# Two recurrent layers: the second layer eight slots behind, its preparation inside the first slots, and another order of TensorE's slot

## What was changed

The second layer runs 8 slots behind instead of 7. Which slots hold whose input lots, and which parity of slots rounds whose pieces, is exchanged. TensorE's slot is first layer, lot, second layer (low and high), lot. The upper bound of weights and state is taken from sums of squares on ScalarE instead of maxima on VectorE. The second layer's scales and weight cuts (in quarters) are made within slots 0 to 5. The last rounding of the first inputs moves, in part, to VectorE, the first layer's second chunk of inputs is cut within slot 0, and TensorE runs its warming matmuls in two places.

```diff
-LAG = 7
+LAG = 8
-SLOTS0, SLOTS1 = (0, 3), (1, 2)
+SLOTS0, SLOTS1 = (0, 1), (2, 3)
+W_PARTS, W_PIECES = 2, 4
+SUM1, TURN1, SPREAD1, TAKE1 = 0, 0, 1, 2
...
         def piece_of(at):
-            if at % 2:
+            if at % 2 == 0:
                 chunk = at // CHUNK[0] + 2
                 return (0, chunk * CHUNK[0] // PIECE + at % CHUNK[0] // PIECE) if chunk < N0 else None
-            return (1, at // 2 - 1) if 2 <= at <= T else None
+            return (1, (at - 3) // 2) if 3 <= at <= T + 1 else None
...
# TensorE, ahead of the slots
-            turn_peaks(0)
+            turn_squares(0)
             spread_early(0)
+            keep_warm(WARM)
             turn_x_peak()
+            keep_warm(WARM)
             spread_set(0)
-            keep_warm(WARM)
...
             pe.wait_ge(w_lo_made[0][W_REC], W_PARTS)
-            turn_peaks(1)
-            spread_early(1)
-            spread_set(1)
             for at, t, u, lots in slots():
                 if t is not None:
                     first_product(t)
+                input_products(lots[0])
                 if u is not None:
...
                     pe.wait_ge(hi_made[1], nth_state(1, u - 1))
                     product_lo(1, u, range(K), range(K))
-                input_products(lots[0])
                 if u is not None:
                     pe.wait_ge(lo_made[1], nth_state(1, u - 1))
                     product_hi(1, u, range(K), range(K)).then_inc(rec_done[1], 1)
                 input_products(lots[1])
+                if at == TURN1:
+                    turn_squares(1)
+                if at == SPREAD1:
+                    spread_early(1)
+                    spread_set(1)
...
# ScalarE
+            def sum_squares(layer, which, n, src, count):
...
+                nc.scalar.activation(squares[:, :size].rearrange("p (k n) -> p k n", k=src.shape[1]), src, ACT.Square,
+                                     accum_out=square_parts[layer][:, which, n:n + 1]).then_inc(square_part_made[layer], 1)
...
+            for n in range(W_PARTS):
+                sum_squares(0, COND, n, h_init[:, of(HALVES[n])], n)
+            for which in (W_IN, W_REC):
+                for n in range(W_PARTS):
+                    sum_weight_squares(0, which, n)
             act.wait_ge(early_made[0], 1)
             for n in range(W_PARTS):
-                round_w(0, W_IN, n, early[0][:, W_IN:W_IN + 1])
+                round_w(0, W_IN, n, early[0][:, W_IN:W_IN + 1], W_PARTS)
+            sum_weight_squares(1, W_IN, 0)
             load_scales(0)
-            round_first(0)
...
             round_first(1)
-            act.wait_ge(early_made[1], 1)
-            for n in range(W_PARTS):
-                round_w(1, W_IN, n, early[1][:, W_IN:W_IN + 1])
-            load_scales(1)
-            for n in range(W_PARTS):
-                round_w(1, W_REC, n, scales[1][:, C_REC:C_REC + 1])
+            sum_weight_squares(1, W_IN, 1)
+            sum_weight_squares(1, W_REC, 0)
             for at, t, u, lots in slots():
...
+                if at == SUM1:
+                    sum_weight_squares(1, W_REC, 1)
+                if at == TAKE1:
+                    act.wait_ge(early_made[1], 1)
+                    load_scales(1)
+                if TAKE1 <= at < TAKE1 + W_PIECES:
+                    for n in range(2):
+                        which, piece = divmod(2 * (at - TAKE1) + n, W_PIECES)
+                        round_w(1, which, piece, scales[1][:, C_REC:C_REC + 1] if which else early[1][:, W_IN:W_IN + 1],
+                                W_PIECES)
                 if u is not None:
                     act.wait_ge(z_made[1], u + 1)
...
# VectorE
-            for which in (W_IN, W_REC):
-                for n in range(W_PARTS):
-                    find_peak_part(0, which, n)
+            sum_parts_of_squares(0)
             find_early(0)
+            take_early(0)
+            for n in range(len(X_ENDS) - 1):
+                if 3 <= n < 3 + W_PARTS:
+                    cut_w(0, W_IN, n - 3, early[0][:, W_IN:W_IN + 1], W_PARTS)
+                find_x_peak_part(n)
+            find_x_cap()
+            find_scales(0)
...
+            take_scales(0)
+            dve.wait_ge(scales_made[0], 1)
+            round_first(0)
+            cut_first(0)
+            fill_scale_row(0)
...
             first_state(0)
-            first_state(1)
+            for n in range(W_PARTS):
+                cut_w(0, W_REC, n, scales[0][:, C_REC:C_REC + 1], W_PARTS)
+            dve.wait_ge(warmed, 2)
+            for half in range(2):
+                nc.vector.memset(gate[half], 0.0).then_inc(gate_cleared, 1)
...
-            cut_first(1)
-            for which in (W_IN, W_REC):
-                for n in range(W_PARTS):
-                    find_peak_part(1, which, n)
-            find_early(1)
-            find_scales(1)
-            dve.wait_ge(scales_made[1], 1)
-            fill_scale_row(1)
-            for n in range(W_PARTS):
-                cut_w(1, W_IN, n, early[1][:, W_IN:W_IN + 1])
-            for n in range(W_PARTS):
-                cut_w(1, W_REC, n, scales[1][:, C_REC:C_REC + 1])
             for at, t, u, lots in slots():
...
                 if t is not None and t < T - 1:
                     cut_h(0, t)
+                if at == 0:
+                    cut_first(1)
+                    first_state(1)
+                if at == TURN1:
+                    sum_parts_of_squares(1)
+                if at == SPREAD1:
+                    find_early(1)
+                    find_scales(1)
+                if at == TAKE1:
+                    take_early(1)
+                    take_scales(1)
+                    dve.wait_ge(scales_made[1], 1)
+                    fill_scale_row(1)
+                if TAKE1 <= at < TAKE1 + W_PIECES:
+                    for n in range(2):
+                        which, n = divmod(2 * (at - TAKE1) + n, W_PIECES)
+                        cut_w(1, which, n, scales[1][:, C_REC:C_REC + 1] if which else early[1][:, W_IN:W_IN + 1], W_PIECES)
                 piece = piece_of(at)
```

More of the change, by code:

```diff
@@ L20 @@
 CHUNK = (8, 4)
-LAG = 7
+LAG = 8
 PIECE = 2
-SLOTS0, SLOTS1 = (0, 3), (1, 2)
+SLOTS0, SLOTS1 = (0, 1), (2, 3)
 MANTISSA, BIAS = 23, 127
+ROOT = 64
 TOP, MOST = 14, 30
+EARLY = 2.0 * BIAS + TOP - ROOT
 STATE = 2.0 ** TOP
-W_PARTS = 2
+W_PARTS, W_PIECES = 2, 4
+SUM1, TURN1, SPREAD1, TAKE1 = 0, 0, 1, 2
 W_IN, W_REC, COND = range(3)
@@ L42, in cond_recurrences @@
     N0, N1 = T // CHUNK[0], T // CHUNK[1]
-    assert T % CHUNK[0] == 0 and x.shape[0] == P and K == 4 and LAG % 4 == 3
+    assert T % CHUNK[0] == 0 and x.shape[0] == P and K == 4 and LAG % 4 == 0
     HALVES = (range(K // 2), range(K // 2, K))
@@ L86, in cond_recurrences @@
         ones_wide = sb("ones_wide", [P, P])
-        peak_parts = per_layer(sb, "peak_parts", [P, 3, W_PARTS])
-        peak = per_layer(sb, "peak", [P, 3])
+        squares = sb("squares", [P, K * K * P // W_PARTS], BF16)
+        square_parts = per_layer(sb, "square_parts", [P, 3, W_PARTS])
+        square_sum = per_layer(sb, "square_sum", [P, 3])
         top = per_layer(sb, "top", [1, 3])
@@ L128, in cond_recurrences @@
                  for par in range(2)] for half in range(2)]
-        acc1 = [bank(f"acc1_{par}")[:, :].rearrange("p (n g t b) -> p n g t b", n=2, g=K, b=B) for par in range(2)]
+        acc1_bank = [bank(f"acc1_{par}") for par in range(2)]
+        acc1 = [a[:, :].rearrange("p (n g t b) -> p n g t b", n=2, g=K, b=B) for a in acc1_bank]
         gate_bank = [bank(f"gate{half}") for half in range(2)]
         gate = [a[:, :2 * K // 2 * B].rearrange("p (k b two) -> p k b two", k=K // 2, two=2) for a in gate_bank]
-        peak_row = gate_bank[0][0:1, P:4 * P].rearrange("p (n q) -> p n q", n=3)
-        spread = gate_bank[0][:, P - 4:P]
+        spare = [gate_bank[0], acc1_bank[1]]
+        top_row = [a[0:1, P:4 * P].rearrange("p (n q) -> p n q", n=3) for a in spare]
+        early_spread, spread = [a[:, P - 3:P] for a in spare], [a[:, P - 7:P - 3] for a in spare]
         warm_out = gate_bank[1][:, :]
@@ L142, in cond_recurrences @@
         b_step, scale_row_made = per_layer(sem, "b_step"), per_layer(sem, "scale_row_made")
-        peak_part_made, peak_made, peak_turned, early_step, early_sent, early_made = (
-            per_layer(sem, n) for n in ("peak_part_made", "peak_made", "peak_turned", "early_step", "early_sent", "early_made"))
+        square_part_made, square_made, squares_turned, early_step, early_sent, early_made = (
+            per_layer(sem, n) for n in ("square_part_made", "square_made", "squares_turned", "early_step", "early_sent",
+                                        "early_made"))
         offset_made, set_step, set_sent, scales_made = (
@@ L158, in cond_recurrences, with w_part @@
         x1_made, out_made, stored = sem("x1_made"), sem("out_made"), sem("stored")
-        def w_part(a, n):
-            return a[:, n * K // W_PARTS:(n + 1) * K // W_PARTS]
+        def w_part(a, n, parts=W_PARTS):
```

(141 more changed lines are left out.)

11 lines of the change are left out of this document (6 added, 5 removed).

## The program it belongs to

```python
# layer 0 (W = [Wh, Wz]):
gate = sigmoid(h @ Wh.T + z_t @ Wz.T + b)
h    = tanh(h * (1 - alpha) + gate * z_t)
x = x + layer0(cond_1024, x)          # all steps
# layer 1:
h = tanh(x_t @ Wx + b + h @ Wh)
x = x + layer1(x, cond_1024)          # all steps
```

## Baseline

| | |
|---|---|
| time, median of 3 runs | 403.3 us (403.12 to 403.88) |
| profiled execution: time / span of the slowest core | 402.47 us / 400.4 us |
| busy: PE / DVE / ACT / POOL | 326.3 / 274.6 / 224.4 / 127.2 us |
| mean granted TensorE clock of the cores | 0.937 to 0.951 |

### Profiler output for the unedited kernel

One profiled execution on the slowest core, in us unless ns is written; L12 is line 12 of the kernel. 1 busy time (PEld: TensorE's weight loads), 2 busy tenths in 40 slices (PEclk: granted clock), 3 DMA queues, 4 the chain that ended last, 5 costly groups with the idle time before them and its releaser, 6 DMA issues.

```text
span 400.4 us, 23064 instructions; the slowest of 8 cores (398.1 to 400.4 us)
## 1 busy us (share of the span) xinstructions
PE 326.3 (81%) x9942; PEld 305.7 (76%) x9942; DVE 274.6 (69%) x1235; ACT 224.4 (56%) x1153; POOL 127.2 (32%) x348
## 2 busy tenths in 40 slices
PE   0104437999999999999999999999999999999874
PEld 0001225899999899998999999989999999899863
DVE  3596885677777777776777777777777777666632
ACT  1012154566666666666666666666666666566631
POOL 2490002233333333333333333333333333332311
PEclk9999855799999999999999999999999999998886
DMA  7990000000000000000000000000000000000000
GB/s 203 299 316 25 0 2 2 4 5 29 6 30 3 32 5 31 4 29 6 24 12 18 16 14 22 8 27 4 31 5 31 4 30 5 30 4 31 4 29 26
DMA packets 5297, 14.09 MB, mean 35 GB/s; under 512 B 838, under 2 KB 1094, under 8 KB 5196
## 3 DMA queue, kind: packets, MB, share of 16 engines
q1 hardware_dynamic: 4896, 12.59, 9.7%
q10 hardware_dynamic: 300, 0.05, 0.1%
HBM read 8.44 MB, written 4.19 MB: 32 GB/s over the span
## 4 chain that ended last, share of the span: by engine, by line
PE 36%; DVE 22%; ACT 16%; POOL 12%; issue 9%; DMA 3%; ACTq 0%; SPq 0%; POOLq 0%; DVEq 0%
PE acc L276 15%; PE acc L286 13%; POOL x L715 7%; ACT h L418 6%; POOL x_leaked L683 5%; DVE arg L582 5%; ACT x_parts L370 5%; DVE z L569 4%; PE acc L259 4%; DVE h_parts L590 3%; ACT gate L412 3%; DMA w_rec<-wh 3%; ACT h_parts L423 2%; DVE x_peak_parts L493 2%; PE acc L261 2%
## 5 line engine op out<-in xcount | busy, mean ns | idle before, releaser
L276 PE MATMUL acc<-h_parts,w_lo_rec 128*128 128x16 f16 x4096 | 159.7, 170 | 23.0 <-ACT h_parts L423 17.2
L276 PEld LDWEIGHTS acc<-h_parts,w_lo_rec 128*128 128x128 f16 x4096 | 131.3, 96 | 36.1 <-ACT h_parts L423 29.1
L286 PE MATMUL acc<-h_parts,w_hi_rec 128*128 128x32 f16 x4096 | 155.7, 177 | 0.7 <-DVE h_parts L590 0.5
L569 DVE TENSOR_REDUCE z<-acc 128x32 f32<-128x64 f32 (+1 forms) x381 | 94.0, 247 | 59.5 <-PE acc L286 36.3
L286 PEld LDWEIGHTS acc<-h_parts,w_hi_rec 128*128 128x128 f16 x4096 | 132.8, 96 | 1.8 <-DVE h_parts L590 0.9
L259 PE MATMUL acc<-x_parts,w_hi_in 128*128 128x128 f16 (+1 forms) x768 | 120.4, 243 | 0.0
L683 POOL TENSOR_TENSOR x_leaked<-h,leak 128x64 f32<-128x64 f32 x127 | 42.3, 333 | 243.4 <-DVE h_parts L590 243.4
L261 PE MATMUL acc<-x_parts,w_lo_in 128*128 128x64 f16 (+1 forms) x768 | 110.6, 206 | 0.0
L590 DVE SCALAR_TENSOR_TENSOR h_parts<-h,h_parts 128x32 f16<-128x32 f32 (+1 forms) x381 | 70.3, 210 | 19.9 <-ACT h_parts L423 15.8
L582 DVE TENSOR_TENSOR_SCAN arg<-gate,x_leaked 128x64 f32<-128x64 f32 x256 | 59.7, 273 | 25.4 <-ACT gate L412 25.1
L259 PEld LDWEIGHTS acc<-x_parts,w_hi_in 128*128 128x128 f16 x768 | 72.2, 100 | 2.5 <-issue 0.3
(11 more groups left out here) (77 smaller groups left out, 161.5 us busy)
## 6 DMA issues: line engine op xcount, KB each, us to landing
out<-outs SPq DMA_DIRECT2D x15, 256.0 KB, 2.4
x_in<-x SPq DMA_DIRECT2D x7, 512.0 KB, 14.8
w_rec<-wh SPq DMA_DIRECT2D x4, 512.0 KB, 14.9
w_in<-wz SPq DMA_DIRECT2D x2, 512.0 KB, 5.8
w_in<-wx SPq DMA_DIRECT2D x2, 512.0 KB, 18.5
x_in<-x SPq DMA_DIRECT2D x2, 256.0 KB, 16.5
out<-outs SPq DMA_DIRECT2D x1, 192.0 KB, 1.9
b_rows<-b ACTq DMA_DIRECT2D x6, 2.0 KB
```

Source lines behind the costliest of these rows:

```text
L276: mm = nc.tensor.matmul(acc[:, 0, at, :], w_lo[layer][W_REC][:, k, g * P:(g + 1) * P], h_parts[layer][:, k, 0, :], start=first and step == ...
L286: mm = nc.tensor.matmul(acc[:, :, at, :], w_hi[layer][W_REC][:, k, g * P:(g + 1) * P], h_parts[layer][:, k, :, :], start=False, stop=k == ...
L569: nc.vector.tensor_reduce(z[layer][:, of(ks), :], acc(chunk), AXIS.X, ALU.add).then_inc(z_made[layer], 1)
```

## A guess before measuring

The prediction took TensorE as nearly saturated mid-kernel, with alternate slots lengthened by waits for ScalarE. It summed 403.3 − 17 (full slots) − 5 (preparation) − 2 (first states) + 2 (extra slot) = 381 us, said 382, range 374 to 393.

## Measured

New time over old: 0.9715, so faster.

| | before | after |
|---|---|---|
| time, median | 403.59 us (403.12 to 404.02, 4 runs) | 392.01 us (391.58 to 392.67, 4 runs) |
| ratio, 95% interval | | 0.9715 (0.9696 to 0.9734) |
| profiled execution: time / span of the slowest core | 402.47 / 400.4 us | 392.67 / 390.9 us |
| busy: PE / DVE / ACT / POOL | 326.3 / 274.6 / 224.4 / 127.2 us | 334.0 / 274.5 / 245.2 / 129.3 us |
| mean granted TensorE clock of the cores | 0.937 to 0.951 | 0.912 to 0.938 |

The account below looks back on a forecast made before the run.

Parts of the forecast that it names:

- A full slot of 2.38 us instead of 2.52, a gain of 17 us: Middle of the kernel: moved second-layer pieces end ScalarE's wait for GpSimd's sum; slots take about 2.38 us, gaining 17 us.
- TensorE's new order gives the second layer's state more time: TensorE's slot: a lot ahead of the second layer's low product gives its state more time; no separate size given.
- 14.1 us of preparation leave the start and cost 9 us inside the slots, a gain of 5, and 2 more from moving the first states: Start: second-layer preparation, 14.1 us alone, costs 9 in the first six slots; first states behind x maxima give perhaps 2.
- The 9 us: First six slots: estimated cost of second-layer preparation there, with two cuts of 2.39 us and small steps holding VectorE.
- the moved first states: Start: moving the first states behind the x maxima was to give perhaps 2 us.
- The extra slot at the end costs 2 us: End of the kernel: the extra slot was to cost about 2 us.
- The way to the other side: ScalarE's second-layer chain tail becomes every slot's wait, preparation costs over 14.1 us, extra slot 2: about 407 us; slower 0.05.
- Both large terms: Full slots at about 2.38 us, gaining 17 us, and preparation moved from the start into the slots, gaining 5.

## Looking back

### Why the prediction was right in direction and too large

The main cause of the measured gain is the one forecast. Before, in every other slot, ScalarE had to round a piece (two steps) of the second layer's input as soon as GpSimd had summed it, and the first layer's gate stood behind that rounding. The change gives the sum a slot more. With the roundings of the pieces and the lots of input products alone put back into their old slots the kernel took 403.3 us, as before (403.0 beside it), and 31.4 us of waits for that sum were back; with them moved it takes 392.0.

**A full slot of 2.38 us instead of 2.52, a gain of 17 us.** The mechanism was right, the term too large: the slot came to 2.44 us and the gain to 11.7. The step that failed was to count only the waits for GpSimd that the change takes away, and not where GpSimd's work lands. With a lag of 8 instead of 7 both residual additions of GpSimd fall into the same slot, and the second starts together with VectorE's cut of the second layer's state, which then takes 0.52 instead of 0.21 us. TensorE's product that needs the cut starts 0.14 us late, and the first layer's scan, next on VectorE, 0.31; which of the two lengthens the slot was not separated. With that addition held until after the cut, and nothing else changed, the kernel took 382.0 us, 10.0 less; two slots in the middle took 2.32 and 2.34 us and the mean full slot 2.36. So the 2.38 that I had allowed was within reach.

This is a rule of the Trainium skill too, on its page "SBUF — State Buffer", section "Who interferes with whom": a VectorE instruction with two inputs in SBUF contends with a GpSimd instruction that reads SBUF, and the one that was issued second is blocked. The traces agree that the cut is held up (0.52 against 0.21 us), though not for the addition's whole 0.45 us on top of its own 0.21; and they agree for the scan, which has one of its two inputs in PSUM and takes 0.49 us a pair with the same addition beside its second half or without.

**TensorE's new order gives the second layer's state more time.** True in the program, worth nothing that the runs resolve: with the old order put back the kernel took 392.25 us.

**14.1 us of preparation leave the start and cost 9 us inside the slots, a gain of 5, and 2 more from moving the first states.** This term failed altogether. Slot 0 started 14.5 us earlier, and slots 0 to 8 took 14.9 us longer. With the whole preparation put ahead of the slots the kernel took 385.7 us, 6.3 less than with it inside, so the placing was a loss of 6.3 us and not a gain of 5. Between these two kernels, placing it inside took 10.1 us off the start, not 14.1, and put 16.7 us into slots 0 to 8, not 9.

The step that failed was to price the work by its durations ahead of the slots. The 9 us held VectorE's cuts of the weights at 4.8 (twice the 2.39 that I read) and small steps for the rest. In the trace the cuts took 7.35 us in the chain that sets the slots, as four pairs of 1.77, 2.54, 1.46 and 1.58; and ahead of each pair stood a rounding on ScalarE, 2.6 us in all, for which the sum had no term. Nor did it ask what runs beside the work in its new place: GpSimd's split of the second layer's bias was moved into the same slots by the same change, and stood beside the first two pairs. With that split alone put ahead the kernel took 387.6 us, 4.4 less, and these pairs took 1.41 and 1.58. Of the 4.4, 2.7 us are shown in slots 1 to 3, on all cores, in VectorE's operations beside the split; the slowest cores of the two executions also differ in slot 0, by 0.9 us, at granted clocks of 0.50 and 1.00. What the rest of the 16.7 us is made of stays open.

In the kernel with the preparation ahead, slot 0 still came 4.4 us earlier than in the kernel before; how much of that is the moved first states (2 in the forecast) and how much the sums of squares in place of maxima was not separated.

**The extra slot at the end costs 2 us.** Measured 1.8 between the two profiled executions; the five other runs with the lag of 8 give 1.0 to 2.4.

**The way to the other side** was named as the second layer's chain on ScalarE becoming a new wait in every slot, and preparation costing more inside the slots than it removes ahead of them. Its second half came true (16.7 us against 10.1). A new wait came too, in every other slot, but from GpSimd through VectorE and not from ScalarE, and it took back only part of the gain.

In sum, the profiled span of the slowest core fell by 9.5 us: 11.7 less in the full slots, 0.5 more up to the ninth slot and 1.8 more at the end; the median time fell by 11.6. Both large terms failed the same way, and 392.0 us lies at the slow end of the range of 374 to 393. The change holds 10.0 us back by where one addition of GpSimd falls and 6.3 by where the preparation stands, each measured alone; a kernel with both mended was not run.

### What to carry to other kernels

When a lag or a slot number changes its parity, write down for every engine, GpSimd too, which of its operations then fall into the same slot, and look for VectorE operations that GpSimd's would meet. When work is moved, price it by the chain that it joins and by what runs beside it in its new place, not by its duration in the old. An addition that nobody waits for can be tied behind the operation that it would disturb: here one wait more was worth 10.0 us.

### What the runs showed of the hardware that was not expected

- A GpSimd addition of 0.45 us, begun 0.01 us ahead of VectorE's cut (201.55 and 201.56), lengthened the cut from 0.21 to 0.52 us; the cut ended 0.08 us after the addition. So not all of the cut's own time came behind it. Before the change the same cut began 0.24 us into such an addition, took 0.29 us, and ended 0.08 us after it as well.
- Small operations on one partition, with one input in SBUF, are lengthened too. Two steps of the second layer's scales, of three elements each, took 0.43 and 0.53 us in the chain; before, with GpSimd idle, they took 0.17 us each. Each ended within 0.03 us of the operation that GpSimd ran beside it. With the bias split alone moved ahead of the slots, the first of them still met GpSimd's addition and took 0.42 us, the second met nothing and took 0.16. The chain after, and GpSimd's timeline:

```profile
51.36 0.43 DVE field L497
51.82 0.53 DVE caps L501
```

```profile
51.31 0.45 POOL L760 TENSOR_TENSOR x<-x_in,h 128x128 f32<-128x128 f32 x1
51.71 0.61 POOL L721 CAST b_part<-b_rows 65x512 bf16<-65x512 f32 x1
```
